# Adding a relative bias to the softmax maxima on VectorE, with other step times and other engines for the fills, in a four-layer transformer kernel

**Profiler page.** The page is one execution under the profiler, slowest core; times in us unless marked ns, Lnnn a source line. Parts: engine busy times, 40 slices in busy tenths (PEclk is TensorE's granted clock), DMA queues, the critical chain, the costliest instruction groups (busy, mean ns, idle before and its releaser), DMA issues. The chain is left out here.

```text
span 2866.7 us, 46471 instructions
## 1 busy us (share of the span) xinstructions
PE 2472.7 (86%) x16466; PEld 1564.1 (55%) x16466; DVE 1544.3 (54%) x3816; ACT 1328.6 (46%) x2462; POOL 590.4 (21%) x594
## 2 busy tenths in 40 slices
PE   3888888999965999999994888888968999999997
PEld 2454454788853666667881344444434555555553
DVE  6777776111114555555334766666636666666652
ACT  0455555444442333331321455555534666665665
POOL 3534332000015654541004111111000000000000
PEclk9999999999987999999995999999989999999998
DMA  3222222677760000000652111111121101111101
GB/s 115 86 88 80 66 89 78 173 213 208 209 184 27 26 26 20 23 15 33 183 163 58 49 50 50 50 51 50 48 67 61 37 25 45 51 51 49 35 25 31
DMA packets 132374, 214.13 MB, mean 75 GB/s; under 512 B 22664, under 2 KB 91824, under 8 KB 125232
## 3 DMA queue, kind: packets, MB, share of 16 engines
q1 hardware_dynamic: 119024, 186.88, 22.4%
q0 software_dynamic: 10240, 20.99, 2.5%
q10 hardware_dynamic: 2880, 3.28, 0.4%
HBM read 158.50 MB, written 51.40 MB: 73 GB/s over the span
## 5 line engine op out<-in xcount | busy, mean ns | idle before, releaser
L536 DVE TENSOR_REDUCE arena<-bank 128x1 f32<-128x512 f32 (+3 forms) x1216 | 776.6, 659 | 487.9 <-PE bank L526 240.5
L602 ACT ACTIVATE arena<-bank 128x512 f32<-128x512 f32 x640 | 373.4, 599 | 352.6 <-PE bank L592 349.0
L512 PE MATMUL bank<-arena 125*128 125x512 bf16 (+3 forms) x1536 | 459.1, 334 | 36.7 <-DMA arena<-q_parts 26.6
L580 PE MATMUL bank<-arena 128*128 128x512 bf16 (+3 forms) x1536 | 441.2, 328 | 25.3 <-ACT arena L602 12.4
L602 ACT ACTIVATE arena<-bank,arena 128x512 f32<-128x512 f32 x512 | 337.5, 688 | 230.7 <-PE bank L580 80.7
L617 PE MATMUL bank<-arena 128*32 128x512 f32 (+3 forms) x3072 | 318.1, 502 | 0.9 <-ACT arena L602 0.8
L580 PEld LDWEIGHTS bank<-arena 128*128 128x128 bf16 x1536 | 136.9, 99 | 248.3 <-ACT arena L602 140.5
L935 POOL DMA_INDIRECT back_rows<-sorted_out,back_now x160 | 154.3, 964 | 501.1 <-issue 227.1
L512 PEld LDWEIGHTS bank<-arena 125*128 125x128 bf16 x1536 | 139.8, 99 | 158.8 <-DVE arena L536 60.5
L1173 ACT ACTIVATE arena<-bank,arena 128x256 f32<-128x256 f32 x320 | 131.9, 471 | 159.4 <-PE bank L1223 159.4
L1019 PE MATMUL bank<-arena 128*128 128x128 f32 x1664 | 202.5, 275 | 0.0
(11 more groups left out here) (250 smaller groups left out, 3750.0 us busy)
## 6 DMA issues: line engine op xcount, KB each, us to landing
arena<-k_parts SPq DMA_DIRECT2D x48, 576.0 KB
arena<-q_parts SPq DMA_DIRECT2D x48, 576.0 KB
arena<-in_L_ffn_w SPq DMA_DIRECT2D x80, 320.0 KB, 3.6
arena<-in_L_ffn_w SPq DMA_DIRECT2D x80, 258.0 KB, 2.9
arena<-sorted_in SPq DMA_DIRECT2D x104, 128.0 KB, 2.6
sorted_out<-arena SPq DMA_DIRECT2D x104, 128.0 KB, 3.5
arena<-in_L_ffn_w SPq DMA_DIRECT2D x24, 512.0 KB, 3.9
k_parts<-arena SPq DMA_DIRECT2D x24, 384.0 KB
```

The source lines that it names most:

```text
L512: ins = pe.matmul(mx[:, k * w:(k + 1) * w], Qx[0:KMAX, h, q * P:(q + 1) * P], Kx[0:KMAX, h, 0:w], start=(k == 0 or not L.causal), stop=not ...
L536: dve.reduce_max(L.mx[:, g % 2, q, heads[0]:heads[-1] + 1], mx[:, 0:w * len(heads)].rearrange("p (j k) -> p j k", k=w), AX.X).then_inc(L.m ...
L580: ins = pe.matmul(st[:, c:c + w], Kx[:, h, kb * P:(kb + 1) * P], Qx[:, h, T - w:T], start=(c == 0), stop=not (L.causal or far), skip_group ...
L602: act.activation(L.probs[:, n % L.PR, 0:w], st[:, 0:w], ACT.Exp, scale=L.scale).then_inc(L.st_free.sem, 1)
```

**Timings so far.**

| | us |
|---|---|
| time, median of 3 runs (2874.67 to 2879.67) | 2877.33 |
| the profiled execution's own time | 2868.49 |
| its span | 2866.7 |
| PE busy | 2472.7 (86%) |
| DVE busy | 1544.3 (54%) |
| ACT busy | 1328.6 (46%) |
| POOL busy | 590.4 (21%) |

**Computes.**

```python
# layer 0 (first), per head; layer 2 (third) is causal in the same way
scores = einsum('bhqd,bhkd->bhqk', qc, k) * scale          # scale = 1/sqrt(8)
scores = where(k_pos > q_pos, -inf, scores)
p = softmax(scores - max(scores))
oc = einsum('bhqk,bhkd->bhqd', p, v)
# ffn of layer 2 (third): one of 8 adapters for each sequence
h = relu(einsum('btd,edh->ebth', x, Wd1) + bd1)
recon = einsum('ebth,ehd->ebtd', h, Wd2) + bd2
losses = mean((recon - x)**2, axis=(2, 3));  idx = argmin(losses, axis=0)
# layer 3 (fourth): no mask, a bias by distance
rel = clip(pos[:, None] - pos[None, :] + (N - 1), 0, 248)  # N = 512
energy = einsum('bhqd,bhkd->bhqk', q, k) + bias_table[rel]
att = softmax(energy / (sqrt(128) * clip(temperature, .1, 10)))
out = einsum('bhqk,bhkd->bhqd', att, v)
```

**Modification.** In the fourth layer the maxima's scores no longer get the bias from TensorE. DVE reduces the columns without bias, and a second DVE instruction adds the transposed bias (`L.tilt`, made once at the layer's start by 32 transposes) to the far blocks and takes their maximum; the two are joined once a group. The layer's ring of probabilities has 8 places instead of 16, and its two hidden matmuls and two GELUs stand side by side. In all three layers the rows of maxima are turned 1.2 units later and the attended values 1 unit later, and several steps of a batch move. One half of each batch's expansions waits until a row of maxima of the batch before has arrived. The fills of the padding rows of `Qx` and `Kx` go from DVE and POOL to ACT, and the zero rows for the first layer's sorted buffer are stored behind the first expansions. The third layer's first batch takes its last four rebuilds later.

```diff
+            L.behind_row = {0: 2} if biased else {1: 3}
...
             for half in range(HALVES):
                 heads = slice(half * H // HALVES, (half + 1) * H // HALVES)
+                if not first and half in L.behind_row:
+                    settle(sp)
+                    sp.wait_ge(L.nmrow.sem, L.nmrow.at(whole(b.index - 1), 16 * L.behind_row[half]))
...
-                far = L.biased and q < 2
                 ins = pe.matmul(mx[:, k * w:(k + 1) * w], Qx[0:KMAX, h, q * P:(q + 1) * P],
-                                Kx[0:KMAX, h, 0:w], start=(k == 0 or not L.causal), stop=not (L.causal or far),
+                                Kx[0:KMAX, h, 0:w], start=(k == 0 or not L.causal), stop=not L.causal,
                                 skip_group_check=L.causal)
-                if far and q == 0:
-                    pe.matmul(mx[:, 2 * P:3 * P], L.bias[:, h, P:2 * P], ident[:],
-                              start=False, stop=False)
-                    ins = pe.matmul(mx[:, 3 * P:4 * P], L.bias[:, h, 0:P], ident[:],
-                                    start=False, stop=True)
-                if far and q == 1:
-                    ins = pe.matmul(mx[:, 3 * P:4 * P], L.bias[:, h, P:2 * P], ident[:],
-                                    start=False, stop=True)
...
-            dve.reduce_max(L.mx[:, g % 2, q, heads[0]:heads[-1] + 1],
-                           mx[:, 0:w * len(heads)].rearrange("p (j k) -> p j k", k=w),
-                           AX.X).then_inc(L.mx_free.sem, 1)
+            far = (2 - q) * P if L.biased and q < 2 else 0
+            ins = dve.reduce_max(L.mx[:, g % 2, q, heads[0]:heads[-1] + 1],
+                                 mx[:, 0:w * len(heads) - far].rearrange("p (j k) -> p j k", k=w - far), AX.X)
+            if far:
+                j = heads[0]
+                dve.wait_ge(L.mx_free.sem, L.mx_free.at(START, n))
+                settle(dve)
+                ins = dve.tensor_tensor_reduce(
+                    out=L.shifted[:, 0:far], in0=mx[:, w - far:w], in1=L.tilt[:, g * HG + j, 0:far], scale=1.0,
+                    scalar=LOWEST, op0=ALU.add, op1=ALU.max, accum_out=L.mx_far[:, g % 2, q, j:j + 1])
+            ins.then_inc(L.mx_free.sem, 1)
...
+            if L.biased:
+                link(dve, L, dve.tensor_tensor(m[:, 0:2, :], m[:, 0:2, :], L.mx_far[:, g % 2], ALU.max))
...
-            pool.memset(L.Kx[c][64:P, :, :], 1.0).then_inc(L.setup.sem, 1)
...
-            dve.memset(L.Qx[c][64:P, :, :], 0.0).then_inc(L.padded.sem, 1)
...
+        def act_attention_setup(act, L, c):
+            words = [P - 64, H * T // 2]
+            q, k = [one[64:P, :, :].rearrange("p h t -> p (h t)").bitcast(F32) for one in (L.Qx[c], L.Kx[c])]
+            act.activation(q, ones[64:P, 0:1].to_broadcast(words), ACT.Copy, scale=0.0).then_inc(L.padded.sem, 1)
+            act.copy(k, ones_pair[64:P, :].bitcast(F32).to_broadcast(words)).then_inc(L.padded.sem, 1)
...
-                    steps += [(begin - LAST_MAX + 2.0, "max_rows", g, 0, b),
-                              (begin - LAST_MAX + 2.6, "copy_rows", g, 0, b),
-                              (begin - LAST_MAX + 2.9, "send_rows", g, 0, b),
-                              (end + 2.2, "attended", g, 0, b), (end + 4.6, "turn", g, 0, b),
-                              (end + 5.4, "divide", g, 0, b)]
+                    steps += [(begin - LAST_MAX + 3.2, "max_rows", g, 0, b),
+                              (begin - LAST_MAX + 3.8, "copy_rows", g, 0, b),
+                              (begin - LAST_MAX + 4.1, "send_rows", g, 0, b),
+                              (end + 2.2, "attended", g, 0, b), (end + 5.6, "turn", g, 0, b),
+                              (end + 6.4, "divide", g, 0, b)]
...
-                sp_spare(sp, L)
                 for n in range(NBATCH):
                     sp_expand(sp, L, whole(n), n == 0)
+                    if n == 0:
+                        sp_spare(sp, L)
...
-                    step for e in range(E2) for step in (
-                        (-30.0 + 1.6 * e, "rebuild", e), (-29.4 + 1.6 * e, "differ", e), (-28.5 + 1.6 * e, "square", e))] + [
-                    (-15.5, "loss", 0), (-14.6, "choose", 0),
+                    step for e in range(E2) for at in [-17.0 + 2.2 * (e - 4) if n == 0 and e > 3 else -31.0 + 1.6 * e]
+                    for step in ((at, "rebuild", e), (at + 0.7, "differ", e), (at + 1.6, "square", e))] + [
+                    (-8.2 if n == 0 else -15.2, "loss", 0), (-7.4 if n == 0 else -14.4, "choose", 0),
...
-                               [bank[3], bank[4], bank[7]], [bank[5], bank[6]], 16, None, True, copies=NHALF)
+                               [bank[3], bank[4], bank[7]], [bank[5], bank[6]], 8, None, True, copies=NHALF)
...
-                    (39.0, "hidden", 0), (39.7, "gelu", 0), (43.8, "hidden", 1), (44.5, "gelu", 1),
+                    (40.2, "hidden", 0), (40.3, "hidden", 1), (41.2, "gelu", 0), (41.3, "gelu", 1),
...
+                    for n in range(H // 2, H):
+                        pe.wait_ge(L.bias_free, n + 1 - len(rounds))
+                        for c in range(4):
+                            h, block = 2 * (n - H // 2) + c // 2, slice(P, 2 * P) if c % 2 == 0 else slice(0, P)
+                            ins = pe.transpose(rounds[n % len(rounds)][:, c * P:(c + 1) * P], L.bias[:, h, block],
+                                               ident[:])
+                        ins.then_inc(L.bias_full, 1)
```

More of the change, by code:

```diff
@@ L25 @@
 TABLE_PARTS = 8
+LOWEST = float(np.finfo(np.float32).min)
 LN_EPS = 1e-05
@@ L166, in build @@
         ones = sb("ones", [P, P])
+        ones_pair = sb("ones_pair", [P, 2], BF16)
         mhalf = sb("mhalf", [P, NT])
@@ L302, in common_signals @@
             L.weights = tally("weights", {0: 16 * 11, 2: 16 * 14, 3: 16 * 10}[n])
-            L.setup, L.padded = tally("setup", 3 * L.copies), tally("padded", L.copies)
+            L.setup, L.padded = tally("setup", 2 * L.copies), tally("padded", 2 * L.copies)
             L.early = Turns(bank[0], early, s("early_full", len(early), 1), s("early_done", len(early), 1))
@@ L724, in pool_attention_setup @@
         def pool_attention_setup(pool, L, c):
[L726 to L727 removed]
             pool.memset(L.Vx[c][:, :, :, HD:VW], 0.0).then_inc(L.setup.sem, 1)
[L729 removed]
+            pool.wait_ge(L.setup.sem, L.setup.at(2 * c + 1))
             pool.memset(L.Vx[c][:, :, :, HD:HD + 1], 1.0).then_inc(L.setup.sem, 1)
[L731 to L737 removed]
+        def act_attention_setup(act, L, c):
[3 more added lines that the diff above has]
+            act.copy(k, ones_pair[64:P, :].bitcast(F32).to_broadcast(words)).then_inc(L.padded.sem, 1)
         def pe_attention_ready(pe, L):
[L740 to L741 removed]
+            pe.wait_ge(L.setup.sem, L.setup.at(2 * L.copies))
+            pe.wait_ge(L.padded.sem, L.padded.at(2 * L.copies))
             pe.wait_ge(consts_cast, 3)
@@ L1089, in own @@
                     (-29.6, "gate2", 0), (-25.6, "rank", 0), (-24.7, "slots", 0), (-23.0, "gates", 0),
-                    (47.2, "turn_att", 0), (47.9, "copy_att", 0), (49.2, "out", 0), (50.0, "add_out", 0)]
+                    (48.2, "turn_att", 0), (48.9, "copy_att", 0), (50.2, "out", 0), (51.0, "add_out", 0)]
             lay_out(L, own)
@@ L1131, in pool_prog @@
                 b = START
+                for c in range(L.copies):
+                    pool_attention_setup(pool, L, c)
                 pool_norm(pool, L, b)
-                pool.wait_ge(L.rs.sem, L.rs.at(b, 2))
-                pool_attention_setup(pool, L, 0)
                 pool.wait_ge(L.weights.sem, L.weights.at(NW))
@@ L1160, in gate, with filled @@
                     act.activation(L.ev[:], L.ev[:], ACT.Exp).then_inc(L.gate_exp.sem, 1)
-                L.own_act = {"loaded": loaded, "gate_exp": gate}
+                def filled(act, L, b, _):
+                    act_attention_setup(act, L, 1)
+                L.own_act = {"loaded": loaded, "filled": filled, "gate_exp": gate}
                 take_steps(act_step, act, L)
@@ L1231, in loaded @@
                 def loaded(dve, L, b, _):
-                    dve_attention_setup(dve, L, 0)
                     dve.wait_ge(L.weights.sem, L.weights.at(NW))
@@ L1246, in filled @@
                 def filled(dve, L, b, _):
-                    dve_attention_setup(dve, L, 1)
                     dve.wait_ge(x_loaded, 16)
@@ L1968, in act_prog @@
             def act_prog(act):
+                for c in range(L.copies):
+                    act_attention_setup(act, L, c)
                 def loaded(act, L, b, _):
@@ L2033, in loaded @@
                 def loaded(dve, L, b, _):
-                    for c in range(L.copies):
-                        dve_attention_setup(dve, L, c)
                     dve.wait_ge(L.weights.sem, L.weights.at(16 * 14))
@@ L2078, in layer3 @@
         def layer3():
-            L = attention_plan(3, False, ["xnT", "k", "q", "v", "merit"],
```

(41 more changed lines are left out.)

7 lines of the change are left out of this document (2 added, 5 removed).

**Outcome.** Faster: a run takes 2.4% less time than it did.

The changed kernel takes 2805.18 us (median of 10 runs, 2795.14 to 2818.14) against 2875.91 us for the kernel before (median of 10 runs too, 2865.91 to 2908.36): a ratio of 0.9755, 95% interval 0.9721 to 0.9789, or about 70 us less. The profiled execution took 2809.2 us, its span is 2807.4 us.

What follows compares the result with a forecast made beforehand. The prediction took TensorE to bound the kernel where the change acts, busy 282.57 of 300 us in the fourth layer. It summed 65 + 35 + 8 - 4, about 104 us less, rounded to 100: 2778 us, between 2740 and 2825.

Steps and rivals of the forecast that it cites:

- the largest term: Fourth layer: taking the maxima's bias off TensorE, 94 us of matmuls, was to gain 65 us.
- transposing the bias at the fourth layer's start: Fourth layer's start: eight rounds of transposes cost about 8 us, half under the expansion, so a loss of 4 us.
- the predicted 94: Fourth layer, TensorE: 768 removed f32 matmul instructions at 0.122 us each make 94 us, under an upper bound of 150.
- with stalls between fuller engines I keep 65 of the 94 us: Fourth layer: of 94 us of removed TensorE matmuls, 65 us were to remain as gain after stalls.
- the worry was DVE: Fourth layer: DVE takes 0.3 us more for each of 256 slots, 75 us, going from about 63% to about 80% busy.
- The later rows: First and third layers: turning the maxima's rows 1.2 slots later avoids waiting for DVE's splitting, 35 us gained in all.
- half was a fair guess: First and third layers: about half the wait at the rows' turning, 37.4 us in each stretch read, was to come back.
- The rebuilds: Third layer: half its rebuilds move behind the first maxima, counted only within the 8 us for the layers' starts.
- The starts: Layers' starts: fills on idle ACT, zero rows behind the first expansions and later third-layer rebuilds were to gain 8 us.
- The other side: Fourth layer: DVE becomes the bound at over 0.7 us more a slot, rows arrive late; about 2890 us, no separate chance.

**Why the prediction was right in its sign and range, and which terms were off.**

The prediction said 2778 us, between 2740 and 2825; 2805 came, in the upper part of the range. That the total held is partly luck: the largest term came out 32 us too large and a loss of 13 us was not priced, while another term was 16 us too small. Put back one at a time in the changed kernel, the parts are worth (us, minus is a gain):

| part | predicted | measured |
|---|---|---|
| bias of the fourth layer's maxima from TensorE to DVE | -65 | -32.8 |
| rows turned later, first and third layers | -35 | -33.0 |
| starts of the layers: fills on ACT, zero rows later, first batch's rebuilds | -8 | -23.8 |
| transposing the bias at the fourth layer's start | +4 | 0 by the marks in the trace |
| third layer's rebuilds about a unit earlier, later batches | not priced | +12.7 |

The measured terms add up to 77 us of gain; the change itself measures 70.7, within what medians that scatter by 10 us leave open. The main causes of the 70 us are thus the moved bias and the later rows of the first and third layers, some 33 us each, and the starts, some 24 us; the moved rebuilds took 13 us back. The fourth layer's other edits (its later rows, attended values, ring and GELUs) were not run alone; together, with the bias back on TensorE, they leave that layer at 675.3 us where it had 672.8.

**The moved bias: right mechanism, half the size.** With the bias put back on TensorE the kernel took 2838.0 us instead of 2805.2. The matmuls removed are 384 pairs at 0.22 us, 84 us, near the predicted 94. The term that was mis-sized is "with stalls between fuller engines I keep 65 of the 94 us": the worry was DVE, and it was TensorE's own waits and its clock that took the gain. DVE's added work, 0.23 us a slot and not 0.3, costs nothing: with the bias left out of the maxima on both engines the kernel took 2810.1 us, the same as the change. In the fourth layer's stretch of exponentials, which holds 361 of the 384 pairs or 79 us of them, TensorE stood idle for 72 us; with the bias back it was 57 us, about 9 of which are the 70 score matmuls missing from that trace (442 records of 512; leaving out as many at random adds 9 us of idle time to the changed kernel's trace), so about 48. That is 24 us given back to waits: those for the rows' DMA were 19.7 us instead of 9.8, those for ACT's exponentials 16.8 instead of 10.5. The granted clock of 0.97 instead of 1.00 over the 567 us that TensorE was busy gives back another 17 us, as an estimate. 79 less 24 and 17 leaves 38, and the layer grew 36 us shorter (675.3 to 639.0).

**Where the waits came from.** Rows sent later have less time to arrive, and each batch has a row that is issued while the next batch's expansions are moving. In one such place the expansions, 2.3 MB, were issued from 2337.35 to 2339.80 us, the row of 12 KB at 2345.65, and the score that needs it started at 2352.07, with TensorE idle for 2.55 us. The row's packets were done 5.9 us behind its issue, where a row with no expansions about took 1.6 us. In the kernel before, the same row took 6.4 us in one batch and was sent early enough: its waits for rows were 1.4 us in the layer. So the change did not make the meeting, it used up the slack; a kernel with the fourth layer's rows alone at their old times was not run. The Trainium skill, in "DMA: Bandwidth & Descriptors", section "Queues, rings and completion order", says that each DMA engine takes turns, a whole packet at a time, between the queue rows that have work. The packets agree in part: from 2350 to 2352 us 13 of the row's 15 packets start among 18 of the expansions'; but that the first of them starts 4.2 us behind the issue, while the 16 DMA engines count as about a fifth busy, is explained by no run here.

Letting TensorE's output product out of the row's way alone moved this wait without a gain (2808.3 us; the wait for rows rose from 19.7 to 32.0 us). With the expansions held behind the third row instead of the second the kernel took 2790.3 us, and with both 2779.9 us: the fourth layer then took 613.6 us, 25 less than with the change. So 25 us more were to be had in that layer by spacing the row, the expansions and the output product; whether the same spacing would also have helped with the bias on TensorE was not run, so this does not show that the move itself is worth the predicted 65 us.

**The later rows: right.** Turned at their old times in the first and third layers, the rows cost 33.0 us, 2838.2 us in all. Part of the old wait (37.4 us in each of the two stretches read) came back as a wait for the rows' DMA, 24.8 us in the first layer and 12.0 us in the third, so half was a fair guess.

**The rebuilds: a term that was missing.** The prediction priced the third layer's moved steps only at its first batch. In the other seven batches the rebuilds moved to one unit earlier, and in each of them one rebuild then waited 1.57 us for a difference that DVE does behind the splitting of the maxima, and matmuls ran at half the clock behind it, in five of the seven batches for some ten microseconds. With these steps back at their old times the kernel took 2792.5 us, 12.7 less, and the third layer's granted clock rose from 0.93 to 0.96. So the moved steps took back most of what the later rows had gained in the third layer. The rest of its clock's fall, from 0.99 to 0.96, stays open.

**The starts: three times the guess.** With the fills, the zero rows and the first rebuilds as before, the kernel took 2829.0 us. The prediction priced only the wait for the first expansions; but the fills also stood ahead of the norm and the projections on DVE and POOL. With the starts as before, the first layer's first exponential came at 70.8 us instead of 63.5; the larger part of the 23.8 us lies behind it. Which of the three edits does how much was not separated.

**The other side did not come, but half of its condition did.** It needed DVE to take more than 0.7 us more on a slot, and the later rows to arrive after the scores that need them. DVE took 0.23 us more and waits for TensorE. The rows did arrive late, once a batch, and cost TensorE 19.7 us of waits in the fourth layer.

**The clock, and what stays open.** The granted clock was 1.00 in the fourth layer of both kernels with the bias on TensorE, and 0.96 or 0.97 in every one of the others. The traces tie its falls to stops of TensorE. In the changed kernel all ten falls in the layer's stretch stand in or right behind a stop of 1.9 to 3.3 us, seven for the rows' DMA and three for ACT's exponentials. In the two kernels with the bias on TensorE no stop was above 1.7 us until one of 2.2 or 2.4 us at the layer's end, where the only fall stands. With the expansions behind the third row and the output product later, the stops for rows all but went, but stops of 2.0 to 4.6 us came at the batch's first maxima, and the clock stayed at 0.97. The Trainium skill, in "TensorE: Matmul & The Clock Gate", section "Part 1: The HAM clock gate (the 'warmup' mystery)", says that the throttled state is the default and that activity releases it; falls at stops agree with that. But a stop's length alone does not decide: four of the seven stops of 1.9 us for ACT in the changed kernel were followed by no fall. And no run here changes the clock and nothing else, so its price of 17 us stays an estimate.

**What to carry to other kernels.**

When work leaves the bounding engine, price what that engine will wait for next, and look for it in transfers as much as in the engine that took the work over: here the engine with 60 us of new work was free, and a 12 KB DMA issued among 2.3 MB of prefetch was not. A step that is made later spends the slack of everything behind it; check what else moves through the same DMA engines in that slack, and hold a prefetch back until just behind a small urgent transfer, then look at what waits for the prefetch (here the first maxima of a batch, 21.7 us). In a schedule of steps by time, check every shifted step against the in-order queues of both engines, since a shift of one unit can put it behind a long chain.

**What the runs showed that was not expected.**

- A stop of TensorE does not by itself bring the half clock. In the changed kernel a stop of 1.57 us in the third layer stood ahead of ten microseconds at the lower of the two levels, 1.2 GHz against 2.4, with matmuls twice as long; in the kernel before, a longer stop in the same layer left the next matmul at its usual length (start, us, engine, line, idle before in brackets):

```profile
1712.41 0.38 PE L559 MATMUL bank<-identb,arena 128*12 128x128 bf16 x4 [2.66 <-DVE arena L548]
```

- Taking matmuls from an engine that was 94% busy lowered its granted clock in that layer from 1.00 to 0.97, as its stops grew from at most 1.7 us within the layer to 3.3 us; about a fifth of the saving went to the clock (17 of 79 us, as an estimate).
- A 12 KB row that is issued among the expansions takes 5.9 us from its issue to its last packet, where one with no expansions about takes 1.6 us, though the DMA engines count as only about a fifth busy meanwhile.
- The add with a running maximum appears as two instructions on DVE, 415 ns over 256 columns and a read of the accumulator of 83 ns; with its shorter first maximum the pair takes 920 ns where one maximum over 512 columns takes 687.
